# Gated cross-attention block: the residual tiles of the last stage are loaded four at a time behind the four stores

## What was changed

Before, behind the store of pair i SyncE issued the load of pair i+2: of the same half for i = 0 and 1, of the next half for i = 2 and 3. Now it issues the four stores of a half first, each when its add is done, and then the four loads of the next half, each when the store from its buffer has landed. At the start of the stage all four residuals of the first half are loaded, the last of them after the buffer it shares with `b2` has been read. The number of transfers, their sizes and their buffers are the same.

```diff
@@ -1237,7 +1237,9 @@
                 for q in range(1, 4):
                     load_w2(q, 0)
                     load_w2(q, 1)
-                for i in range(2):
+                for i in range(PAIRS):
+                    if i == PAIRS - 1:
+                        sp.wait_ge(b2_low, 1)
                     load_x2(0, 0, i)
 
                 def pairs(k, h):
@@ -1245,15 +1247,13 @@
                     for i in range(PAIRS):
                         sp.wait_ge(added, ev(pair(k, h, i), 1))
                         sp.dma_start(rows(out_v, k, h, i), x2[:, i, :, :]).then_inc(x2_out[i], 16)
-                        i2, h2, k2 = (i + 2, h, k) if i + 2 < PAIRS else (i + 2 - PAIRS, 1 - h, k + h)
-                        if known(k2) and k2 >= NBLK:
-                            continue
-                        if not (known(k) and k2 == 0 and h2 == 0):
-
-                            sp.wait_ge(x2_out[i2], 16 * (2 * k2 + h2))
-                        elif i2 == PAIRS - 1:
-                            sp.wait_ge(b2_low, 1)
-                        load_x2(k2, h2, i2)
+                    h2, k2 = 1 - h, k + h
+                    if known(k2) and k2 >= NBLK:
+                        return
+                    for i in range(PAIRS):
+
+                        sp.wait_ge(x2_out[i], 16 * (2 * k2 + h2))
+                        load_x2(k2, h2, i)
```

## The program it belongs to

```python
x = x + tanh(g_xattn[0]) * xattn(layernorm(x), ctx_1024, ...)      # x: (32, 224, 512) f32
x = x + tanh(g_ffn[0]) * ffn(layernorm(x), Wc, bc, W1, b1, W2, b2)
...
    # ffn: groups of 32 tokens, 128 expert sets, each takes one token of a group
    inner = relu(einsum('bnesd,esdf->bnesf', permuted, W1) + b1)
    result_permuted = einsum('bnesf,esdf->bnesd', inner, W2) + b2
    result = einsum('bnesd,bntes->bntd', result_permuted, perm)
```

## Where the time went without the edit

| | before |
|---|---|
| median of 3 runs | 1875.23 us |
| profiled execution, own time | 1877.22 us |
| its span | 1875.4 us |
| TensorE matmul busy | 1730.0 us (92%) |
| VectorE busy | 1158.9 us (62%) |
| ScalarE busy | 724.7 us (39%) |
| residual loads (56 of 256 KB), median from issue to landing | 3.7 us |
| output stores (56 of 256 KB), median from issue to landing | 2.9 us |
| TensorE busy share in the last six of 40 slices | 6, 8, 8, 8, 8, 7 tenths |

### Profiler output for the unedited kernel

One profiled execution on the slowest core, in us unless ns is written; L12 is line 12 of the kernel. 1 busy time (PEld: TensorE's weight loads), 2 busy tenths in 40 slices (PEclk: granted clock), 3 DMA queues, 4 the chain that ended last, 5 costly groups with the idle time before them and its releaser, 6 DMA issues. The chain is left out here.

```text
span 1875.4 us, 46432 instructions
## 1 busy us (share of the span) xinstructions
PE 1730.0 (92%) x18368; PEld 1531.0 (82%) x18368; DVE 1158.9 (62%) x2096; ACT 724.7 (39%) x1459; POOL 484.2 (26%) x546
## 2 busy tenths in 40 slices
PE   8999999999999999999999999999749994688887
PEld 6899999999999989999999999898638773556564
DVE  4566666666766666666666666665414442666665
ACT  3343344343443433434434433434114442445452
POOL 0234223233223242232332232432213311101110
PEclk9999999999999999999999999999769997799999
DMA  6122232222222222322222222221393225945554
GB/s 196 54 73 79 90 103 90 72 72 83 99 99 78 72 78 86 104 93 72 72 82 94 98 85 72 72 82 40 104 278 105 69 68 105 170 131 150 128 156 125
DMA packets 190768, 186.44 MB, mean 99 GB/s; under 512 B 76320, under 2 KB 154656, under 8 KB 186528
## 3 DMA queue, kind: packets, MB, share of 16 engines
q1 hardware_dynamic: 190656, 184.74, 33.2%
HBM read 135.16 MB, written 49.55 MB: 98 GB/s over the span
## 5 line engine op out<-in xcount | busy, mean ns | idle before, releaser
L480 POOL TENSOR_TENSOR ctxL<-ctx_raw,ctxH 125x512 fp32r<-125x512 f32 x192 | 253.5, 1355 | 36.6 <-ACT ctxH L568 36.6
L728 PE MATMUL ps<-probsTL,ctxH 125*128 125x224 f32 x768 | 216.2, 282 | 0.0
L496 ACT ACTIVATE probs<-ps,exp_shift 128x750 f32<-128x750 f32 x64 | 56.7, 886 | 403.8 <-DVE exp_shift L601 403.8
L730 PE MATMUL ps<-probsTH,ctxH 125*128 125x224 f32 x768 | 210.7, 274 | 0.0
L729 PE MATMUL ps<-probsTH,ctxL 125*128 125x224 f32 x768 | 210.1, 274 | 0.0
L473 POOL TENSOR_TENSOR x<-x,out_bias_row 128x512 f32<-128x512 f32 x64 | 81.1, 1289 | 454.4 <-DMA x<-in_x 446.4
L1400 PE MATMUL ps_down<-w2T,hidden_wide 64*64 64x128 f32 x3584 | 127.1, 288 | 64.5 <-DVE w2T L1333 35.8
L1400 PEld LDWEIGHTS ps_down<-w2T,hidden_wide 64*64 64x64 f32 x3584 | 108.7, 141 | 86.6 <-issue 82.5
L728 PE MATMUL ps<-ctxTL,atH 128*96 128x376 f32 (+1 forms) x512 | 172.6, 337 | 0.9 <-DVE x L638 0.9
L1314 ACT ACTIVATE stage<-ps_down 128x512 f32<-128x512 f32 x224 | 120.8, 627 | 132.5 <-PE ps_down L1400 125.0
L729 PE MATMUL ps<-ctxTH,atL 128*96 128x376 f32 (+1 forms) x512 | 171.1, 334 | 0.0
(11 more groups left out here) (141 smaller groups left out, 4086.3 us busy)
## 6 DMA issues: line engine op xcount, KB each, us to landing
ctx_raw<-in_ctx SPq DMA_DIRECT2D x32, 1500.0 KB
x_pairs<-x_scratch SPq DMA_DIRECT2D x56, 256.0 KB, 3.7
out<-x_pairs SPq DMA_DIRECT2D x56, 256.0 KB, 2.9
tok<-halves_scratch SPq DMA_DIRECT2D x3, 3584.0 KB, 29.0
xn<-in_x SPq DMA_DIRECT2D x32, 256.0 KB, 3.1
x<-in_x SPq DMA_DIRECT2D x32, 256.0 KB, 4.3
x_scratch<-x SPq DMA_DIRECT2D x32, 256.0 KB, 2.1
halves_scratch<-token_halves SPq DMA_DIRECT2D x32, 256.0 KB, 2.9
```

The costliest lines, as they stand in the source:

```text
L480: pool.tensor_tensor(ctxL[:, c, :], ctx_raw[1 - par][:, c, :], ctxH[:, c, :].bitcast(F32), ALU.subtract).then_inc(ctx_low, 1)
L496: act.activation(probs[0:n, q, :].rearrange("p (a b) -> p a b", b=KH), score_view(q), ACT.Exp, bias=shift[0:n, q, 1:2], scale=SCALE, accum ...
L728: pe.matmul(out, lh, rl, start=first, stop=False)
L730: return pe.matmul(out, lh, rh, start=False, stop=last)
```

## On the chip

Run time went down by 0.7%.

| | before | after |
|---|---|---|
| median of 5 runs each | 1874.7 us (1871.1 to 1876.25) | 1863.86 us (1854.5 to 1865.3) |
| ratio after / before, 95% interval | | 0.993 [0.9908, 0.9952] |
| profiled execution, span | 1875.4 us | 1862.0 us |
| TensorE matmul busy | 1730.0 us (92%) | 1724.7 us (93%) |
| residual loads, median from issue to landing | 3.7 us | 3.9 us |

The account below looks back on a forecast made before the run. The prediction took TensorE, paced by ScalarE's copies, to bound the last stage. About 3 us from the loop plus 6 us from the end made 9 us, 1875 to 1866 us, range 1861 to 1872.5.

Parts of the forecast that it names:

- The 69.4 us of VectorE's waits for loads: Last stage: VectorE idles 28 times for third and fourth residuals; nearly all 69.4 us goes, little of it on the path.
- The loop would give back about 3 us: Last stage before its end: of TensorE's 6.5 us waiting for turned answers, about 3 us would be saved.
- the turning of w2: First block of the last stage: claimed to cause TensorE's longest wait for turned answers, 3.4 us, instead of the residual.
- Late adds cost TensorE only tenths in a steady half: Steady half of the last stage: an add that waited 4.49 us cost TensorE 0.39 us.
- The end would be 6 us shorter: End of the last stage, nothing left to overlap: last add starts at 1865.5 instead of 1871.95, about 6 us earlier.
- The strongest way to a slower time: Last stage: bursts of four 256 KB transfers delay instruction fetches and loads, some 1 us a half, 1883 us; slower 0.04.

## Looking back

### Why the prediction was right in its direction and time, and low on the loop

The prediction was 1866 us (1861 to 1872.5); measured were 1863.86 us against 1874.7 us, a ratio of 0.993 [0.9908, 0.9952]. The main cause of the gain: residual loads no longer hold VectorE between the adds of a half, and TensorE, which bounds the stage, no longer waits behind it, 6.5 us for turned answers in the body of the stage and 4.2 us for freed banks at its end. About half of the gain lies in the last block, where nothing is left to overlap: with the new order in the last block alone the kernel took 0.9969 of before [0.9954, 0.9984]. The other half lies ahead of it: with the new order everywhere but there it took 0.9962 [0.9949, 0.9975]. Below, "the loop" is the stretch from the first add of the stage to the first add of the last block, "the end" what follows it, and a steady half one between the first and the last block.

- **The 69.4 us of VectorE's waits for loads would nearly all go, and little of them is on the path.** Right: 4.8 us are left, and the kernel gained 10.8 us between the medians. The rest of the 69.4 us turned into waits of VectorE for ScalarE's staging (8.8 to 63.7 us). With VectorE held for 3.3 us between the second and third add of each half, everything else as after the change, TensorE waited in no steady half, and the loop took 212.2 us, against 212.4 without the hold: a wait inside the slack is free. (In the first block, where the slack is smaller, it waited 1.6 us, which gaps 1.8 us shorter made up.)
- **The loop would give back about 3 us.** This is the step that failed, and it failed by one attribution: TensorE's longest wait for turned answers, 3.4 us in the first block, was put down to the turning of w2 and left out of the sum. It was the loads. They held VectorE for 5.55 us there, its slack against TensorE in that half is 2.1 us, and the difference is the wait. With the first half alone loaded ahead, and w2 turned as before, that wait was gone; with all loads ahead and VectorE held by hand for 5.2 us it was back (2.8 us). The term should have been the whole 6.5 us, and 1.0 us more for TensorE's clock: behind the wait 64 matmuls took 5.77 us at a granted clock of 0.74, after the change 4.79 us at 1.00. The profiled loop gained 9.3 us. No run shows that the other 1.8 us are the change's: one gap of TensorE and the lower clock behind it cost 3.3 us less after the change, and this gap varied from nothing to 3.30 us between kernels with the same loads.
- **Late adds cost TensorE only tenths in a steady half.** Right for the halves in which the loads held VectorE for 5.1 to 5.5 us (0.3 to 0.4 us each), but in one half, where the third and fourth add waited 4.24 and 2.53 us, it was 1.57 us. The cost is not a share of the wait; it is what exceeds the slack, here about 5 us, so the uneven halves make it.
- **The end would be 6 us shorter, the last add 10.5 us behind the first add of the last block.** Right, slightly low: it was 9.9 us (1848.60 to 1858.54, the end of the last group of adds less one add), where the kernel before needed 16.9 (1855.02 to 1871.95), and the end went from 20.4 to 13.4 us. The banks come free early, and TensorE's waits of 2.98 and 1.19 us for them are gone. Its granted clock in the end was 0.81 before and 1.00 after, so the last 64 matmuls took 4.78 and not 6.20 us; the prediction had no such term. They are hidden behind the loads now, which land last: VectorE still waits 4.77 us for them.
- **The strongest way to a slower time: bursts of four transfers that delay instructions and the loads of hidden and choices.** It did not come. The gaps in which TensorE waited for nothing shown were 9.7 us before and 9.2 us after. Its price does not follow from its own rate either: 1 us in each of 14 halves on top of the forecast is 1880 us and not 1883. It was rather the interleaved order that was delicate: with stores and loads still in turn, but each load one pair earlier, the waits for answers fell to 1.5 us, yet the gaps were 12.7 us, TensorE's busy time in the loop 4.8 us above that of the kernel after, and the time that of before (1.0001 [0.9983, 1.0019]). Part of that busy time is the clock's: behind one gap of 1.82 us it was 0.50, and 51 matmuls took 3.25 us where the kernel after needs 1.74. With the transfers of the kernel after and VectorE held for about as long (3.3 us a half) the kernel took 0.9938 [0.9914, 0.9962]. So the length of VectorE's wait does not explain it; what else differs is where the transfers lie and how even the waits are, and no run parts the two. Why these gaps are longer stays open.

### What to carry to other kernels

An engine's idle time is worth what the bounding engine waits for it, plus the end, where nothing overlaps: read both from the bounding engine's rows, and when such a wait has two possible sources, look whether the work ahead of it was itself held by the wait that goes. The slack can be read from the rows once the wait is gone: what the engine then waits for its own input, and how early its result lies ready before the bounding engine takes it (here 2.1 us in the first block and about 5 us in a steady half). A hold below it is free, one above it costs the excess, so look at the longest holds and not at the mean. An idle TensorE can cost a second time, as its clock may be lower behind the wait. When a hold is put back by hand, check that the filler operation slows no other engine.

### What the runs showed of the hardware

Two additions of VectorE with both inputs in SBUF (2.6 us each), put between its adds by hand, stretched GpSimd's group of eight products from 4.8 to 9.3 us; one product took up to 3.17 us, where the median is 0.61. Turns of the same length, with one input, left it at 4.6 to 4.7 us. The Trainium skill, page "SBUF — State Buffer", section "SBUF: two separate sides", says that a VectorE operation with two SBUF inputs and a GpSimd operation that reads SBUF take a shared pair of ports as a lock for the whole instruction; the two traces agree, as the longest product is about one addition (2.6 us) and its own 0.6 us.

TensorE's largest gap stands at the same point of the program in the kernels before and after: behind the 128 matmuls that end block 3, where the loop over pairs of blocks jumps back, with 5.62 us before and 5.93 us after; in the kernel after with VectorE held for 5.2 us by turns it was 3.96 us, and with stores and loads in turn, each load one pair earlier, 6.30 us. The Trainium skill, page "Runtime: NRT & Kernel Launch", section "Instruction fetch mechanics", says that a taken branch whose target is not in the current window costs a fetch by DMA before the engine goes on; the place of the gap agrees with it, and no run here took the branch away.

TensorE's granted clock was lower behind some of its idle times and not behind others: 64 matmuls took 5.77 us behind 3.38 us of waiting (clock 0.74, kernel before), 5.91 us behind 2.78 us (0.71, held 5.2 us by turns), but 4.80 us behind 2.94 us (1.00, held 5.2 us by additions) and 4.79 us behind 1.51 us (1.00, each load one pair earlier). What decides between them is not shown.
